# Second layer of a two-layer transformer: diagonal exponentials and their values kept in fp32, keys' cosines and the first rotation additions on VectorE

**Profile.** One profiled execution on the slowest core, in us unless ns is written; L12 is line 12 of the kernel. 1 busy time (PEld: TensorE's weight loads), 2 busy tenths in 40 slices (PEclk: granted clock), 3 DMA queues, 4 the chain that ended last, 5 costly groups with the idle time before them and its releaser, 6 DMA issues. The chain is left out here.

```text
span 298.0 us, 7157 instructions; the slowest of 8 cores (292.0 to 298.0 us)
## 1 busy us (share of the span) xinstructions
PE 252.0 (85%) x2831; PEld 185.4 (62%) x2831; DVE 205.1 (69%) x485; ACT 177.2 (59%) x334; POOL 171.0 (57%) x156
## 2 busy tenths in 40 slices
PE   6899996999787747887878787989889999999982
PEld 2345663665334435666656565767788787999981
DVE  5456594438568666598996999664966984669553
ACT  2376945444331565697965797656736569566660
POOL 3235468940000299999999567766703664656662
PEclk9599997999999977799986999999999999999997
DMA  5999945025000000000000003656300000000000
GB/s 135 243 184 159 198 127 144 3 51 92 0 2 0 1 1 2 0 2 2 1 2 0 2 3 93 189 145 175 112 2 3 0 2 3 2 0 3 20 0 19
DMA packets 7489, 15.84 MB, mean 53 GB/s; under 512 B 2048, under 2 KB 4256, under 8 KB 7200
## 3 DMA queue, kind: packets, MB, share of 16 engines
q1 hardware_dynamic: 6320, 10.95, 13.1%
q0 software_dynamic: 432, 3.93, 8.2%
q10 hardware_dynamic: 704, 0.50, 0.6%
HBM read 19.05 MB, written 0.26 MB: 65 GB/s over the span
## 5 line engine op out<-in xcount | busy, mean ns | idle before, releaser
L784 PE MATMUL ps<-region 64*128 64x256 bf16 (+7 forms) x524 | 55.9, 270 | 10.1 <-DVE mxw L1629 6.0
L497 POOL TENSOR_TENSOR region<-stage,region 128x512 bf16<-128x512 f32 x32 | 37.2, 1167 | 36.2 <-ACT region L760 36.2
L784 PE MATMUL ps<-masks_b,ident_b 128*128 128x128 bf16 (+2 forms) x258 | 46.7, 289 | 3.8 <-DVE mv L1355 2.6
L784 PE MATMUL ps<-xh,gu_b 128*128 128x256 bf16 x384 | 48.1, 273 | 0.8 <-DVE stage L1833 0.6
L784 PEld LDWEIGHTS ps<-region 64*128 64x128 bf16 (+3 forms) x524 | 30.7, 99 | 24.3 <-DVE mxw L1629 7.8
L1833 DVE TENSOR_TENSOR stage<-region,ps 128x256 f32<-128x256 f32 x64 | 26.3, 418 | 19.5 <-ACT region L766 18.6
L784 PEld LDWEIGHTS ps<-xh,gu_b 128*128 128x128 bf16 x384 | 36.0, 98 | 5.9 <-DVE stage L1833 2.4
L784 PEld LDWEIGHTS ps<-masks_b,ident_b 128*128 128x128 bf16 x258 | 20.2, 101 | 23.0 <-issue 10.2
L766 ACT ACTIVATE region<-ps 128x256 f32<-128x256 f32 x64 | 24.3, 386 | 16.6 <-PE ps L784 16.3
L1629 DVE TENSOR_REDUCE mxw<-ps 128x2 bf16<-128x512 f32 (+3 forms) x32 | 25.7, 824 | 6.3 <-PE ps L784 6.0
L784 PE MATMUL ps<-down_b,region 128*128 128x128 bf16 x384 | 26.5, 219 | 1.6 <-POOL region L497 1.6
(11 more groups left out here) (221 smaller groups left out, 504.0 us busy)
## 6 DMA issues: line engine op xcount, KB each, us to landing
gu_b<-in_gu POOLq DMA_DIRECT2D x1, 2048.0 KB, 26.1
first_w<-in_gu SPq DMA_DIRECT2D x4, 512.0 KB, 3.7
stage<-in_gu SPq DMA_DIRECT2D x4, 512.0 KB, 3.8
stage<-in_wqkv SPq DMA_DIRECT2D x2, 512.0 KB, 14.6
first_w<-in_down SPq DMA_DIRECT2D x2, 512.0 KB, 3.9
stage<-in_down SPq DMA_DIRECT2D x2, 512.0 KB, 4.2
down_b<-in_down POOLq DMA_DIRECT2D x1, 1024.0 KB, 10.6
wqkv_b<-in_wqkv POOLq DMA_DIRECT2D x1, 768.0 KB, 13.9
```

The source lines that it names most:

```text
L497: pool.tensor_tensor(h1[:, m % 4, 1, :], h1f[:, m % 4, :], h1[:, m % 4, 0, :], ALU.subtract)\
L784: return pe.matmul(o, l, r, start=start, stop=stop, skip_group_check=True)
```

**Timings so far.**

- time, median of 3 runs (lowest to highest): 298.65 us (298.02 to 299.32)
- the profiled execution: its time / its span: 299.84 us / 298.0 us
- TensorE matmul busy: 252.0 us, 85%
- VectorE busy: 205.1 us, 69%
- ScalarE busy: 177.2 us, 59%
- GpSimd busy: 171.0 us, 57%
- granted TensorE clock of the core, mean: 0.949
- first rotation instruction of layer 1 on GpSimd, start: 102.53 us
- last scaling of layer 1 on GpSimd, end: 179.63 us
- GpSimd, start of round 3's sine parts to start of round 4's: 129.37 to 138.33 us, 8.95 us a round

**Computes.**

```python
def _L1_attn_ref(x, wqkv, wo, q_norm_w, k_norm_w):
    B, T, C = x.shape
    qkv = jnp.einsum('btc,oc->bto', x, wqkv)
    q, k, v = jnp.split(qkv, 3, axis=-1)
    q, k, v = (to_heads(q), to_heads(k), to_heads(v))      # (B, 16, T, 64)
    q = q / sqrt(mean(q * q, -1) + 1e-6) * q_norm_w
    k = k / sqrt(mean(k * k, -1) + 1e-6) * k_norm_w
    q = _rope(q, cos, sin)      # [x1 * cos - x2 * sin, x1 * sin + x2 * cos]
    k = _rope(k, cos, sin)
    attn = jnp.einsum('bhtd,bhsd->bhts', q, k) * D ** (-0.5)
    attn = jnp.where(causal, attn, -jnp.inf)
    attn = softmax(attn, axis=-1)
    out = jnp.einsum('bhts,bhsd->bhtd', attn, v)
    return jnp.einsum('bte,ce->btc', out.transpose(0, 2, 1, 3).reshape(B, T, H * D), wo)
x = x + _layernorm(_L1_attn_ref(_layernorm(x), ...))
```

**Patch.** Pieces of exponentials on the diagonal are written once, in fp32, into the storage that held their high and low parts, and the low parts on VectorE go away for them. Their product with the values is one fp32 matmul in place of three bf16 ones, so the values are kept in fp32 too: `v1_a` for the first half of the tokens, which keeps its bf16 pair as well for the pieces off the diagonal, and `v1_b` for the second half, whose bf16 pair goes away. The keys' cosines go from GpSimd to VectorE, which reads the projected tile in PSUM. In the first three rounds the two rotation additions go from GpSimd to VectorE, and GpSimd makes both sine parts before the first scaling. Waits are changed to fit; the columns of ones are set in the new tiles.

```diff
@@ -61,6 +61,9 @@
 ROW_UNITS = ((((1, 0), (0, 256)),), (((3, 0),), ((2, 0),)))
 COUNT1 = tuple(len(PIECES1[r // QUADS]) for r in range(ROUNDS))
 FIRST1 = tuple(sum(COUNT1[:r]) for r in range(ROUNDS + 1))
+KINDS1 = tuple(kind for r in range(ROUNDS) for _, kind in PIECES1[r // QUADS])
+EXPS1 = tuple(sum(1 if k == DIAG else 2 for k in KINDS1[:i + 1]) for i in range(len(KINDS1)))
+LOWS1 = tuple(sum(k == OFF for k in KINDS1[:i + 1]) for i in range(len(KINDS1)))
 OUT_AT = {(6, 0): (0,), (6, 1): (1,), (6, 2): (2,), (6, 3): (3,), (7, 0): (-1,), (7, 1): (4,)}
 TAKE_AT = {(6, 1): 0, (6, 2): 1, (6, 3): 2, (7, 0): 3, (7, 2): 4}
 HALVES = 2 * NE * FC
@@ -199,9 +202,11 @@
         ao = region2[:, 0:4096].rearrange("p (t n) -> p t n", t=T)
         aoT = [region[:, 10752 + 512 * r:11264 + 512 * r] for r in range(3)]
         hT1 = stage[:, 0:2, :].rearrange("p r n -> p (r n)")
-        p1 = [[a.bitcast(BF16).rearrange("p (k s) -> p k s", k=2) for a in group] for group in (
-            (region2[:, 4096:5120], region2[:, 5120:6144], region[:, 8192:9216], stage[:, 1, :]),
-            (region2[:, 6144:6912], region[:, 9216:9984], region[:, 9984:10752], norm[:, 0:768]))]
+        p1_off = (region2[:, 4096:5120], region2[:, 5120:6144], region[:, 8192:9216], stage[:, 1, :])
+        p1 = [[a.bitcast(BF16).rearrange("p (k s) -> p k s", k=2) for a in p1_off],
+              [region2[:, 6144:6912], region[:, 9216:9984], region[:, 9984:10752], norm[:, 0:768]]]
+        v1_a = [p1_off[n][:, 0:HT * 4 * (HD1 + 1)].rearrange("p (t h d) -> p t h d", t=HT, h=4) for n in (0, 1, 3, 2)]
+        v1_b = vmem[:, :].rearrange("p (t h d) -> p t h d", t=T, h=H)[:, HT:T]
         em = norm[:, 768:1280].rearrange("p (t d) -> p t d", t=T)
...
@@ -435,8 +440,11 @@
             pool.dma_start(down_b[:, 0, :], ins["down"]).then_inc(high_loaded["down"], 16)
             pool.wait_ge(mix_ready, len(GATE_PARTS))
-            pool.memset(v1[:, :, :, 0, HD1:HD1 + 1], 1.0)
-            pool.memset(v1[:, :, :, 1, HD1:HD1 + 1], 0.0).then_inc(v1_ones, 1)
+            pool.memset(v1[:, half(0), :, 0, HD1:HD1 + 1], 1.0)
+            pool.memset(v1[:, half(0), :, 1, HD1:HD1 + 1], 0.0)
+            for q in range(QUADS):
+                pool.memset(v1_a[q][:, :, :, HD1:HD1 + 1], 1.0)
+            pool.memset(v1_b[:, :, :, HD1:HD1 + 1], 1.0).then_inc(v1_ones, 1)
             pool.wait_ge(csq_set, 1)
             def heads_of(a):
@@ -454,20 +462,13 @@
                 pool.tensor_tensor(dst[:, :, :, 0:mid], src[:, :, :, mid:HD1], sines(0, mid), ALU.mult)
                 pool.tensor_tensor(dst[:, :, :, mid:HD1], src[:, :, :, 0:mid], sines(mid, HD1), ALU.mult).then_inc(b_t2, 1)
-            def key_cosines(r):
-
-                if r:
-                    pool.wait_ge(b_zn, 2 * r)
-                pool.tensor_tensor(heads_of(rot1[1]), heads_of(qraw[1]),
-                                   csq[:, 1, 0, half(r // QUADS)].unsqueeze(2).to_broadcast([P, HT, 4, HD1]), ALU.mult)\
-                    .then_inc(b_tk, 1)
-
             def rotate(p, a):
                 n = 2 * p + a
-                pool.wait_ge(b_t2, n + 1)
-                pool.wait_ge((b_t1, b_tk)[a], p + 1)
-                pool.tensor_tensor(rot1[a], rot1[a], rot2[a], ALU.add).then_inc(b_z, 1)
+                if p >= FILL:
+                    pool.wait_ge(b_t2, n + 1)
+                    pool.wait_ge((b_t1, b_tk)[a], p + 1)
+                    pool.tensor_tensor(rot1[a], rot1[a], rot2[a], ALU.add).then_inc(b_z, 1)
                 pool.wait_ge(b_z, n + 1)
                 pool.wait_ge(b_rinv, n + 1)
                 if n >= 4:
@@ -482,9 +483,12 @@
                     rotate(p, 1)
                 for p in new:
                     sine_part(p, 0)
-                    rotate(p, 0)
-                    sine_part(p, 1)
-                    key_cosines(p)
+                    if p < FILL:
+                        sine_part(p, 1)
+                        rotate(p, 0)
+                    else:
+                        rotate(p, 0)
+                        sine_part(p, 1)
             for k in range(QKV_CHUNKS, CHUNKS):
                 split_chunk(k)
@@ -634,7 +638,7 @@
                 n = 2 * p + a
                 act.wait_ge(pj, 3 * p + a + 1)
                 if p:
-                    act.wait_ge((b_t2, b_tk)[a], p if a else n - 1)
+                    act.wait_ge(b_t2, n - 1)
                 act.copy(qraw[a], bank(tile_bank(p, a))).then_inc(b_copied, 1)
             def square_tile(p, a):
@@ -663,8 +667,11 @@
             def high_values(r):
                 c, quad = divmod(r, QUADS)
                 act.wait_ge(pj, 3 * r + 3)
-                act.copy(v1[:, half(c), 4 * quad:4 * quad + 4, 0, 0:HD1],
-                         bank(tile_bank(r, 2)).rearrange("p (t h d) -> p t h d", t=HT, h=4)).then_inc(v1_hi, 1)
+                src = bank(tile_bank(r, 2)).rearrange("p (t h d) -> p t h d", t=HT, h=4)
+                dst = v1_b[:, :, 4 * quad:4 * quad + 4, 0:HD1] if c else v1_a[quad][:, :, :, 0:HD1]
+                act.copy(dst, src).then_inc(v1_f, 1)
+                if c == 0:
+                    act.copy(v1[:, half(0), 4 * quad:4 * quad + 4, 0, 0:HD1], src).then_inc(v1_hi, 1)
             def copy_max1(r):
                 act.wait_ge(nm_ps, r + 1)
@@ -676,10 +683,14 @@
                 i, w = FIRST1[r] + m, WIDTH1[PIECES1[r // QUADS][m][1]]
                 src = ps[:, slot1(i):slot1(i) + 2, 0:w]
-                dst = weights1(r, m)[:, 0, :].rearrange("p (h s) -> p h s", h=2)
                 if m == 0 and r >= 2:
                     act.wait_ge(pv1, 2 * (r - 1))
                 act.wait_ge(sc1, i + 1)
+                if KINDS1[i] == DIAG:
+                    act.activation(weights1(r, m).rearrange("p (h s) -> p h s", h=2), src, ACT.Exp, scale=SCALE1)\
+                        .then_inc(e1, 1)
+                    return
+                dst = weights1(r, m)[:, 0, :].rearrange("p (h s) -> p h s", h=2)
                 act.activation(dst, src, ACT.Exp, scale=SCALE1).then_inc(e1, 1)
                 act.activation(src, src, ACT.Exp, scale=SCALE1).then_inc(e1, 1)
@@ -1051,12 +1062,21 @@
                 if r < FILL:
                     if r:
                         pe.wait_ge((b_t1, b_copied, v1_lo)[kind], (r, 2 * r, r)[kind])
+                        if kind == 1:
+                            pe.wait_ge(b_tk, r)
+                        if kind == 2:
+                            pe.wait_ge(v1_f, r)
                 elif kind == 0:
-                    pe.wait_ge(b_t1 if r == FILL else v1_lo, r)
+                    if r == FILL:
+                        pe.wait_ge(b_t1, r)
+                    else:
+                        pe.wait_ge(v1_f, r)
+                        pe.wait_ge(v1_lo, min(r, QUADS))
                 elif kind == 1:
                     pe.wait_ge(b_t1, r + 1)
                 else:
                     pe.wait_ge(b_copied, 2 * r + 2)
+                    pe.wait_ge(b_tk, r + 1)
                 c, quad = divmod(r, QUADS)
                 q = slice(kind * H * HD1 + 256 * quad, kind * H * HD1 + 256 * quad + 256)
                 for kx, kw in ((0, 0), (0, 1), (1, 0)):
@@ -1090,12 +1110,16 @@
                 c, pair = r // QUADS, 2 * (r % QUADS) + u
                 pe.wait_ge(nm_ready, r + 1)
                 pe.wait_ge(b_lo, 2 * r + 2)
-                if i >= 2:
-                    pe.wait_ge(lo1, i - 1)
+                if i >= 2 and KINDS1[i - 2] == DIAG:
+                    pe.wait_ge(e1, EXPS1[i - 2])
+                elif i >= 2:
+                    pe.wait_ge(lo1, LOWS1[i - 2])
                 elif i:
                     pe.wait_ge(v1_lo, FILL)
+                    pe.wait_ge(v1_f, FILL)
                 else:
                     pe.wait_ge(b_copied, 2 * FILL)
+                    pe.wait_ge(b_tk, FILL)
                 if kind == DIAG:
                     for n, (j, col, w) in enumerate(parts1(r, kind)):
                         for hh in range(2):
@@ -1146,8 +1170,11 @@
             def values1(r, u):
                 c, quad = divmod(r, QUADS)
                 if u:
-                    pe.wait_ge(lo1, FIRST1[r + 1])
-                    pe.wait_ge(v1_lo, r + 1)
+                    pe.wait_ge(e1, EXPS1[FIRST1[r + 1] - 1])
+                    pe.wait_ge(v1_f, r + 1)
+                    if c:
+                        pe.wait_ge(lo1, LOWS1[FIRST1[r + 1] - 1])
+                        pe.wait_ge(v1_lo, QUADS)
                     if r == 0:
                         pe.wait_ge(v1_ones, 1)
                     pe.wait_ge(mx1_done, FIRST1[min(r + 3, ROUNDS)])
@@ -1157,15 +1184,17 @@
                     pe.wait_ge(ao_done, 2 * r - u)
                 n = (2 * r + u) % 4
                 for t in range(HT):
-                    blocks = [(p1[OFF][n], WIDTH1[OFF], HS * j + P * t, j) for j in range(2 * c)]
-                    blocks += [(p1[DIAG][n], WIDTH1[DIAG], HS if j else P * t, 2 * c + j) for j in range(t + 1)]
                     for hh in range(2):
```

(60 more changed lines are left out.)

**Effect.** The edit cost 2.4% of the run time.

The changed kernel takes 305.53 us (median of 4 runs, 305.01 to 306.07) against 298.55 us: 1.024 times the time before, 95% interval 1.0214 to 1.0264. It is slower, not 11 us faster. The profiled execution took 305.2 us, its span is 303.4 us.

A forecast was written before the change was run, and what follows sets the result against it. GpSimd was taken to pace eight rounds at 8.95 us each. Savings of about 5, at most 6.3 and perhaps 1 us, less 1.5 us for hand-overs, gave 11 us off 298.65: 287.7 us, range 281 to 294.

The forecast's parts named there:

- the value products on the diagonal: Second layer's attention, TensorE: a third as many products in fp32, taken as even with the cheap 65-column bf16 form, no time change.
- In the first three rounds about 5 us were to be saved: Second layer's first three rounds: VectorE, not GpSimd, then paces, near 7 us a round; about 5 us saved of 11.4.
- the 0.69 us an addition that was forecast: First three rounds: each rotation addition moved to VectorE was estimated at the key cosines' price, about 0.69 us.
- the forecast's own 7 us a round: First three rounds of the second layer: VectorE sets the pace near 7 us a round, against GpSimd's 8.95 us.
- GpSimd was to stay the pace of the other five rounds: Last five of eight rounds: GpSimd still paces and loses the key cosines, 5 x 1.27, 6.3 us saved at most.
- Shorter chains of exponents: Last rounds, after GpSimd is done: shorter exponent chains gain perhaps 1 us.
- The way to the other side: VectorE takes key cosines first, holding the shared bank against the next projection; TensorE's clock stays 0.8 longer: 301 us; slower 0.06.

**Why the prediction was wrong.**

The measured outcome first. The changed kernel takes 305.5 us and not 287.7, because a diagonal piece's product with its values, in fp32, takes more than twice the TensorE time of the three bf16 products that it replaces. With three bf16 products in their place and everything else of the change kept, the kernel took 0.9855 of the time before, 294.2 us; that is 1.0239 - 0.9855 of the time before, or 11.5 us, less. Without the moves to VectorE, the same replacement took the kernel from 1.0270 to 0.9903, 11.0 us. Both agree with the trace: 16 passes over the values with 0.76 to 0.89 us more in each, 13 us. These 11.5 us are the larger part of the miss of 18 us. The rest, 294.2 against 287.7 us, is gains that were forecast and did not come.

**The step that failed: the value products on the diagonal, a third as many but in fp32, were taken as even on TensorE.** The prediction read that the 65-column bf16 form is cheap, which it is (192 of them in 7.7 us busy), and gave the fp32 form no price of its own. In the trace, instructions of a run start at nearly equal distances, and that distance is the price; the mean of one (198 ns in bf16, 274 ns in fp32) is not, as they overlap. The bf16 ones start 29 to 35 ns apart, 18 of them in 0.72 us: (0.72 - 0.20) / 17 = 31 ns. The fp32 ones start 112 ns apart. An fp32 product is two instructions, so 2 x 112 = 224 ns against 3 x 31 = 93 ns. The trace before had fp32 instructions to measure this on (TensorE's timeline of the kernel before, then the weight loads of both forms after):

```profile
194.97 1.16 PE L784 MATMUL ps<-c_wo,region 128*128 128x128 f32 x8
```
```profile
L795 PEld LDWEIGHTS ps<-region 128*128 128x128 f32 x48 | 5.7, 192 | 0.2 <-ACT nmT L680 0.2
...
L795 PEld LDWEIGHTS ps<-vmem,region 128*128 128x128 bf16 x62 | 3.5, 106 | 0.1
```

Those are four products of the output projection, 128 columns each, and behind the first instruction they too start 112 ns apart. In the 96 products of the 16 passes, 224 against 93 ns each is 12.6 us more if the number of columns doesn't matter, and 112 against 93 ns is 2 us if the price halves with it. It was a term of 2 to 13 us on an engine 85% busy, and the prediction wrote zero. The columns turned out not to matter: 65 and 128 of them both cost 112 ns an instruction. The Trainium skill, FP8 and Floating Point Precision, TensorE Precision Notes, says that a true fp32 product takes four passes through the array. As an estimate by that page, four passes of 31 ns would be 124 ns a product and 3 us in all; the runs show 224 ns and 11 us, and the measurement decides. The Trainium skill, TensorE: Matmul & The Clock Gate, Weight-path perf modes, adds that the fast weight load is on only for inputs that aren't fp32. The trace agrees in the weight loads, 192 ns for one of these in fp32 against 106 ns in bf16. The fp32 weight loads also start 112 ns apart, whatever the columns, which points to them as the pace. But in bf16 runs loads and products keep one distance too, and no run here parted the weight load from the passes.

**Why little of it was hidden.** Idle TensorE time could have held the 13 us. In what follows, a round's maxima are turned when TensorE transposes the row maxima of its scores. While GpSimd paced, there was some idle time, and up to round 3's turned maxima the changed kernel lost nothing. But TensorE was then 7.79 of 8 us busy, so no slack was left for a gain. In the last rounds GpSimd is done, and each pass over the values stands in order between the turned maxima and the next scores or the output; nothing runs beside it on TensorE. From round 5's maxima to round 7's the changed kernel took 2.5 us more than the kernel before, from there to the first expert product 3.6 us more. Against the same kernel with three bf16 products in place of each fp32 one, the four stretches from round 0's turned maxima over round 3's, 5's and 7's to the first expert product took 26.4, 28.0, 31.4 and 24.4 us for 25.8, 24.2, 29.0 and 19.3: almost all of the 11.6 us between the two lies behind round 3's maxima, and 1.6 us of it is the lower clock that five of the eight cores had in 150 to 166 us.

**In the first three rounds about 5 us were to be saved; measured were 0.2 us** (from the first projection to the first product with the maxima in the scores, "the first scores" below: 21.2 us before, 21.1 after). The pace did pass to VectorE, as predicted, with 14.9 of 16 us busy, but at a higher price than the 0.69 us an addition that was forecast. (By the forecast's own 7 us a round, against 8.95, the saving would be 5.9 us.) Three of VectorE's additions, of which the second ran while GpSimd was idle, and GpSimd's sine part, which is two instructions, beside the first (timelines of the changed kernel):

```profile
109.38 1.12 DVE L1640 TENSOR_TENSOR gu_b<-gu_b,stage 128x512 f32<-128x512 f32 x1
...
118.03 0.68 DVE L1640 TENSOR_TENSOR gu_b<-gu_b,stage 128x512 f32<-128x512 f32 x1
...
120.70 1.44 DVE L1640 TENSOR_TENSOR gu_b<-gu_b,stage 128x512 f32<-128x512 f32 x1 [0.28 <-POOL stage L463]
```
```profile
109.22 0.73 POOL L462 TENSOR_TENSOR stage<-gu_b,csq 128x256 f32<-128x256 f32 x1
109.91 1.18 POOL L463 TENSOR_TENSOR stage<-gu_b,csq 128x256 f32<-128x256 f32 x1
```

Beside GpSimd an addition takes 1.0 to 1.4 us, by itself 0.68. In all eight cores every addition that started beside a running GpSimd instruction ended 0.55 us after that one's end, however much of it was left, as if most of the addition had waited for it. It goes the other way too: the sine part's second instruction, which started while the addition ran, took 1.18 us and not 0.72, and the first, which was there before the addition, kept its 0.73. The instructions of VectorE that read PSUM keep their 0.68, the keys' cosines among them. This is the rule of the Trainium skill, SBUF — State Buffer, Who interferes with whom: an instruction of VectorE with two SBUF inputs contends with one of GpSimd that reads SBUF. The trace agrees, with 1.04 us on average against 0.68. With the additions back on GpSimd the first scores came 1.9 us earlier in the median of the cores, with fp32 products and without, so in that stretch the move of the keys' cosines paid and that of the additions did not. The kernel was 1.8 us faster (1.3 us without fp32 products), in both cases with intervals that overlap.

**GpSimd was to stay the pace of the other five rounds, for 5 x 1.27 us: not found.** Even without the fp32 products, the stretch from round 0's turned maxima to round 3's took 25.8 us against 26.7 before: 8.6 us a round, where GpSimd needs 8.95 - 1.27 = 7.7. No engine is full there (TensorE 27.7, VectorE 25.6, GpSimd 25.2 of 32 us). TensorE's waits in 104 to 207 us of the kernel with bf16 products (us in total, times, longest):

```profile
PE ps L795 <- DVE mxw L1674: 7.5, 9, 2.5
PE ps L795 <- DVE gu_b L1636: 3.3, 3, 1.6
```

L1674 is VectorE's maxima, L1636 the keys' cosines: once GpSimd is relieved, TensorE waits for VectorE, and VectorE for TensorE and ScalarE. That this ring of waits alone set the 8.6 us was not tried.

**Shorter chains of exponents were to be worth about 1 us in the last rounds: found, and more elsewhere.** The relief of VectorE and ScalarE alone, without the moves and with bf16 products, took 0.9903 of the time before, 2.9 us less. From round 5's turned maxima to the first expert product it gained 0.7 us. Most came earlier, from round 3's turned maxima to round 5's, where TensorE's clock had been low. Two stretches of the kernel before show it (length, busy us and instructions of TensorE, its weight loads, VectorE, ScalarE and GpSimd, then the granted clock):

```profile
150.00:158.00 8.00, 5.49 (x49) 3.29 (x48) 7.15 (x9) 5.63 (x11) 7.62 (x10) 0.80 0.00 0
158.00:166.00 8.00, 7.68 (x100) 6.24 (x100) 5.77 (x11) 4.72 (x10) 6.92 (x7) 0.78 0.01 2
```

Before, six of the eight cores had a granted clock of 0.73 to 0.85 there, a mix of the two levels of 1.2 and 2.4 GHz, and took 27.4 us from round 3's turned maxima to round 5's; the two at 1.00 took 25.1 us. With the relief and bf16 products all eight cores had 1.00, and took 24.4 us without the moves and 24.2 us with them. So some 2.3 of the 3.0 us go with the clock. What kept the clock up is not shown, and no run changed it alone.

**The way to the other side** that the prediction named, VectorE holding the shared bank for the keys' cosines, is real but was not what happened. With the moves alone, VectorE still making all low parts, TensorE waited 6.5 us for the keys' cosines and the kernel took 1.0139 of the time before. In the changed kernel that wait is 1.6 us.

**What to carry to other kernels.**

Before three bf16 products are traded for one in fp32, measure how far apart the instructions of a run of each form start: the mean of one says nothing on the price, and the fp32 products that were already in the trace, though twice as wide, would have given it. A change that frees three engines and loads the fourth is priced by what the fourth does in order where the others are already done, here the last rounds. An elementwise operation with both inputs in SBUF took VectorE half as long again while GpSimd worked, and one that reads PSUM didn't; so move the PSUM readers first, and price the others by rows where both engines work.

**What the runs showed of the hardware.**

- At the full clock the instructions of fp32 products with 128x128 weights start 112 ns apart with 65 columns and with 128 columns, and a product is two of them, 224 ns; bf16 ones with 65 columns start 29 to 35 ns apart. The first fp32 instruction behind a bf16 one starts 137 to 138 ns after it. Reading the bf16 halves at a step of two elements cost next to nothing: 18 in 0.75 us against 0.72 us.
- A 128x512 fp32 addition from SBUF to SBUF takes VectorE 0.68 us with GpSimd idle and 1.0 to 1.4 us when it starts beside one of GpSimd's instructions. A 128x256 instruction of GpSimd that starts beside such an addition takes up to 1.18 us instead of 0.72; one that is already running keeps its time.
- The granted clock at the start of the second half of the tokens (150 to 166 us) was 0.79 in six of eight cores of the kernel before, 0.89 in five of the changed kernel's and in four with the fp32 pieces alone, and 1.00 in all cores of four other kernels. In the kernel before it went with 2.3 us, in the changed kernel with 1.6 us.
